# The order of two sets of statistics on VectorE in the recurrent stage of a decoder kernel

### What is the reference?

```python
def step(carry, wx_t):
    h, c, n, m = carry
    raw = wx_t + jnp.einsum('bhd,hdgo->bhgo', h, rk) + b
    ...
    hn = jax.nn.sigmoid(og) * cn / nn
    return ((hn, cn, nn, mn), hn)
...
mu = y.mean(-1, keepdims=True)          # statistics of h, for each head
var = y.var(-1, keepdims=True)
y = (y - mu) * lax.rsqrt(var + EPS) * gnw.reshape(H, DH)
...
for l in range(L):
    x = x + _slstm_layer(_ln(x, ln1_w[l]), ...)   # _ln: statistics of the layer's input
    x = x + _ffn(_ln(x, ln2_w[l]), ff_up[l], ff_down[l])
```

### What does the change do?

The two `bn_stats` on h move ahead of the wait for the layer input and of its `bn_stats` and `bn_aggr`. No operation is added or taken away.

```diff
@@ -506,14 +506,14 @@
                 dve.wait_ge(ct_done, j + 1)
                 nc.vector.scalar_tensor_tensor(out=xst[:].rearrange("p n t -> p (n t)"), in0=ct[:], scalar=1.0, in1=part[:, j % 2, 0],
                                                op0=ALU.add, op1=ALU.mult).then_inc(xs_done, 1)
+                for n in range(HALF):
+                    dve.wait_ge(h_done, HALF * j + n + 1)
+                    nc.vector.bn_stats(head_stat[:, n, :], h[:, n * P:(n + 1) * P].rearrange("p (r d) -> p d r", r=2)).then_inc(gn_stat, 1)
                 reach(dve, x_moved, DMA * j)
                 reach(dve, x_loaded, DMA * j)
                 nc.vector.bn_stats(stat1[:], xr[:, j % XRING, :]).then_inc(ln1_stat, 1)
                 dve.wait_ge(ln1_stat, j + 1)
                 nc.vector.bn_aggr(mv1, stat1[:]).then_inc(ln1_mv, 1)
-                for n in range(HALF):
-                    dve.wait_ge(h_done, HALF * j + n + 1)
-                    nc.vector.bn_stats(head_stat[:, n, :], h[:, n * P:(n + 1) * P].rearrange("p (r d) -> p d r", r=2)).then_inc(gn_stat, 1)
                 dve.wait_ge(growth_log, j + 1)
```

### What does the profiler show before the change?

The page is one execution under the profiler, slowest core; times in us unless marked ns, Lnnn a source line. Parts: engine busy times, 40 slices in busy tenths (PEclk is TensorE's granted clock), DMA queues, the critical chain, the costliest instruction groups (busy, mean ns, idle before and its releaser), DMA issues. The chain is left out here.

```text
span 3620.6 us, 168876 instructions
## 1 busy us (share of the span) xinstructions
PE 3509.0 (97%) x71457; PEld 2344.2 (65%) x71489; DVE 3363.6 (93%) x9400; ACT 3040.9 (84%) x6636; POOL 2307.3 (64%) x2515
## 2 busy tenths in 40 slices
PE   5999999999999999999999986999999999999997
PEld 3666666666666666666666653666666666666665
DVE  8999999999999999999999986999999999999987
ACT  4999999999999999999999983777777777777775
POOL 3777777777777777777777755555555555555552
PEclk9999999999999999999999998999999999999998
DMA  2001222110101000111000100000000000100000
GB/s 84 26 25 26 55 60 57 26 26 25 26 26 26 26 26 26 26 26 26 26 26 26 27 26 27 25 25 25 25 25 25 25 25 25 36 25 25 25 8 10
DMA packets 99981, 104.35 MB, mean 29 GB/s; under 512 B 17297, under 2 KB 95005, under 8 KB 98729
## 3 DMA queue, kind: packets, MB, share of 16 engines
q1 hardware_dynamic: 99224, 93.56, 9.0%
HBM read 48.52 MB, written 17.53 MB: 18 GB/s over the span
## 5 line engine op out<-in xcount | busy, mean ns | idle before, releaser
L572 POOL TENSOR_TENSOR conv_products<-normed_features,conv_taps_by_token 128x256 f32<-128x256 f32 (+1 forms) x837 | 756.5, 918 | 604.2 <-ACT normed_features L355 419.6
L299 PE MATMUL banks<-up_centred,after_cell_features 128*32 128x336 f32 x8928 | 683.7, 446 | 6.6 <-DVE after_cell L534 6.4
L787 POOL TENSOR_TENSOR exps_of_both_halves<-scores 128x256 f32<-128x256 f32 x512 | 404.0, 813 | 275.8 <-ACT scores L1067 273.3
L299 PEld LDWEIGHTS banks<-up_centred,after_cell_features 128*32 128x32 f32 x8928 | 300.2, 109 | 305.5 <-issue 245.2
L306 PE MATMUL banks<-down,hidden_features 112*32 112x256 f32 x6696 | 420.5, 383 | 0.9 <-issue 0.8
L1067 ACT ACTIVATE scores<-scores 128x512 f32<-128x512 f32 x512 | 302.4, 623 | 81.4 <-DVE scores L1218 81.4
L394 ACT ACT_TABLE_LOAD x279 | 358.0, 1283 | 5.0
L373 ACT ACT_TABLE_LOAD x279 | 358.0, 1283 | 5.0
L585 POOL TENSOR_TENSOR conv_partial_sums<-conv_products,conv_partial_sums 128x512 f32<-128x512 f32 x279 | 358.5, 1285 | 0.0
L1218 DVE SCALAR_TENSOR_TENSOR scores<-banks,score_top 128x512 f32<-128x512 f32 x512 | 317.3, 681 | 6.4 <-PE banks L893 2.9
L273 PE MATMUL banks<-recurrent_weights,h_features 64*32 64x256 f32 x8928 | 314.2, 380 | 0.0
(11 more groups left out here) (224 smaller groups left out, 9943.5 us busy)
## 6 DMA issues: line engine op xcount, KB each, us to landing
layer_inputs<-layer_outputs SPq DMA_DIRECT2D x279, 96.0 KB, 2.0
layer_inputs<-in_x SPq DMA_DIRECT2D x280, 32.0 KB, 1.8
x_scratch<-layer_outputs SPq DMA_DIRECT2D x279, 32.0 KB, 2.2
x_tokens<-in_x SPq DMA_DIRECT2D x32, 256.0 KB, 3.0
context_features<-in_ctx SPq DMA_DIRECT2D x32, 256.0 KB, 3.7
layers_out<-x_scratch SPq DMA_DIRECT2D x32, 256.0 KB, 2.8
out<-result SPq DMA_DIRECT2D x64, 128.0 KB, 1.8
up_centred<-in_ff_up SPq DMA_DIRECT2D x1, 2688.0 KB
```

What stands on the lines that cost most here:

```text
L299: mm = nc.tensor.matmul(bank[group(l), b, 0:UP], xmt[:, n, group(l)], up[:, l, n, at:at + UP], start=n == 0, stop=n == HALF - 1, skip_grou ...
L572: return nc.gpsimd.tensor_tensor(prod[:, i:i + n], xnt[:, j % NRING].rearrange("p n t -> p (n t)")[:, None, :].broadcast_to([P, n, HALF * ...
L787: nc.gpsimd.tensor_tensor(psum[:, i % RING, :], pr[:, i % RING, 0:S], pr[:, i % RING, S:2 * S], ALU.add).then_inc(halves_added, 1)
```

### How long did it take before?

| what | value |
|---|---|
| time, median of 3 runs (lowest to highest) | 3622.69 (3621.88 to 3623.4) |
| the profiled execution: its time, its span | 3622.36, 3620.6 |
| busy over the span: PE, DVE, ACT, POOL | 97%, 93%, 84%, 64% |
| busy between 1000 and 1500: PE, DVE, ACT, POOL | 499.08, 483.68, 485.72, 361.80 |
| granted clock of PE between 1000 and 1500 | 1.00 |
| starts of four successive L485, DVE's first operation of a step | 1001.10, 1008.57, 1016.04, 1023.50 |
| mean of one L528 between 500 and 1900 | 0.517 |
| median time from issue to landing, layer_inputs<-layer_outputs | 2.0 |

### What did the forecast say?

PE never idles in an undisturbed step of 7.47 us. Of some 20 slips of 0.52 us, 10.4 us in all, 17 or 18 go: 9 us off 3622.7 gives 3613.7 us, range 3609 to 3620.

### What happened to the run time?

Run time stayed within half a per cent, down by 0.22%.

The changed kernel took 3613.97 us (median of 14 runs, 3611.42 to 3616.55), the kernel before beside it 3622.28 us (14 runs, 3618.4 to 3624.41). The ratio is 0.9978, with a 95% interval of 0.9969 to 0.9986: 8.3 us less. The profiled execution has a span of 3610.2 us (3620.6 before); PE is busy 97% of it, DVE 93%, ACT 84%, POOL 64%, as before.

What follows compares the result with a forecast made beforehand.

Steps and rivals of the forecast that it cites:

- Where the kernel is bound: In an undisturbed step PE never idles and a step takes 7.47 us.
- most steps would not change: In most steps the input is in time, the scales come out at the same moment, and nothing is gained.
- What the gain is: Statistics of h, 0.47 us, run while a late input is on its way, hiding 23 VectorE waits, 9.4 us together.
- Why a short wait costs 0.52 us: VectorE idled 0.26 us ahead of L511; L528 missed its place between two POOL operations; step 7.99 instead of 7.47 us.
- The sum: Of some 20 slips of 0.52 us, 10.4 us in all, 17 or 18 go: 9 us off.
- The count of 20: PE waited 20 times for L534, taken as some 20 slips of 0.52 us.
- What remains of the longest waits: About 0.25 us of the longest layer-input wait stays unhidden and seldom pushes L528 behind POOL.
- The way to a slower kernel: bn_aggr waiting for its bn_stats puts L528 behind POOL's boundary: 279 slips of 0.52 us, 3768 us; slower 0.06.

### Why was the prediction right?

**Where the kernel is bound, and that most steps would not change: right.** The forecast said that the swap is worth nothing in a step whose input is there in time. Undisturbed steps take 7.47 us in both kernels, PE is busy for 499.08 us between 1000 and 1500 before and for 499.34 after, and from the start of L507 to that of L518 it is 1.34 us in both (1010.83 to 1012.17 before, 1011.83 to 1013.17 after).

**What the gain is: right, and shown.** The main cause of the 8.3 us (3622.28 to 3613.97 us) is that some 20 of the 279 layer inputs land late, and the wait for them no longer holds VectorE up: the two bn_stats on h, about 0.49 us together, run meanwhile. VectorE waited 23 times for the layer input before, 9.4 us together, and 3 times after, 0.7 us. The inputs are as late as ever (20 transfers of 3.6 us or more before, 17 after, between 300 and 2000 us). With the order left alone and the statistics taken of a row that is already there, so that nothing waits ahead of them, the kernel took 3614.64 us beside 3622.71 us, the same ratio of 0.9978.

**Why a short wait costs 0.52 us: right.** The forecast said that a delay of VectorE costs nothing up to a point, and then a whole slip, because the normed input L528 misses its place ahead of POOL's sum L582. Over the kernel before, L528 took 0.41 to 0.51 us whenever it started 0.12 us or more ahead of the sum, and 0.90 to 0.97 us when it started 0.01 to 0.09 us ahead; later starts are shorter by as much as they are later, since all end at the same place, 0.15 us behind the sum. So DVE's idle times ahead of L511 from 0.26 to 0.71 us all gave steps of 7.96 to 8.00 us, 19 of them; the four shorter waits left no long step. An operation of 0.20 us added to every step made the normed input 0.06 us later; that cost nothing in some 255 steps, and 0.38 us in 20 where VectorE was a little later for another reason (3628.67 us in all). An added operation of 0.34 us made it 0.17 to 0.20 us later; that cost 0.43 us in 228 steps, while in 37 others it started 0.11 us or more ahead of the sum, got in and took 0.41 us (3716.21 us in all). With this second operation added and POOL's sum held back until the normed input was written, the mean of the normed input fell from 842 to 408 ns, and the kernel took 3674.09 us.

The page "SBUF — State Buffer" of the Trainium skill says in its section "Who interferes with whom" that VectorE in a two-port mode and GpSimd shut each other out for a whole instruction, that the one that issues first goes first, and that a VectorE instruction with two inputs in SBUF contends with a GpSimd instruction that reads SBUF. The trace agrees that a loser waits out the other's instruction: every long L528 ended 0.15 us behind the sum. That the first one wins does not show in the recorded starts: L528 lost although its start is recorded 0.01 to 0.09 us ahead of the sum's. In which mode L528 ran no run here shows. The operation with two SBUF inputs that makes the decay logit (L548 before) agrees as well: with the operation of 0.34 us added and POOL's sum held back it ran into POOL's next sum and took 728 ns instead of 427.

**The sum: right in size, with one term that is off and one left out.** Forecast were some 20 slips of 0.52 us with 17 or 18 gone, 9 us. In the traces 19 steps paid for a DMA wait before and 1 after, so 18 x 0.52 = 9.4 us. The count of 20 was read from PE's waits for L534, and took slips with it that have another cause: three steps, near 78, 477 and 1440 us, have a long L528 behind an idle stretch of 0.4 us between L518 and the log normaliser, and they are there after the change too (near 77, 475 and 1433 us). What the forecast left out is the first step, 9.86 us before and 9.37 after; as it took from 9.06 to 10.05 us in other kernels with the old order, these 0.5 us are not shown to come of the change. The two traced executions lie 10.4 us apart and the medians 8.3, some 16 slips of 0.52 us; the 95% interval of the ratio, 0.9969 to 0.9986, leaves room for 5 to 11 us. That the medians came within 0.3 us of the 3613.7 that were forecast is therefore in part luck; the mechanism does not rest on it.

**What remains of the longest waits: right as a rule.** The forecast said that what the statistics of h can't hide seldom matters. Three waits are left, 0.3 us at most, and one of them, of 0.30 us, cost a step of 7.99 us, since it still carried L528 into POOL's sum. The other two, of 0.16 and 0.20 us, left L528 0.18 and 0.13 us ahead of the sum, and their steps took 7.46 us.

**The way to a slower kernel: it did not come.** It needed bn_aggr, now with nothing between it and L518, to put L528 behind POOL's sum in every step. The 1.34 us above show that the order has no cost in such a step, and L528 starts 0.31 us ahead of the sum in an undisturbed step after (1014.01 and 1014.32), as before (0.32, from 1013.01 to 1013.33).

### What carries over to other kernels?

An engine's mean idle time says little about a wait that strikes rarely. List the iterations by length, and look at what the long ones have in common; here 23 waits of 0.4 us on average stood for 8 us of a loop that looked full. Work that needs nothing from outside belongs between the issue of a transfer and the first wait for it, even where the transfer is nearly always in time. And a small delay can cost more than itself where the next operation must slip in between two operations of another engine: measure the distance to that edge before adding work ahead of it.

### What did the runs show of the hardware?

- The edge is sharp. In the kernel before, L528 went in between POOL's two operations when it started 0.12 us or more ahead of the second (0.41 to 0.51 us), and lost to the second when it started 0.01 to 0.09 us ahead (0.90 to 0.97 us). With an operation of 0.34 us added to every step, six normed inputs started 0.11 us ahead: five took 0.41 us and one 0.99.
- A slip can keep itself going. In that same kernel groups of up to 21 steps in a row had a normed input of 0.41 us, and after a slip step upon step slipped, since POOL's sum then came some 0.1 us earlier in the step (4.67 against 4.76 us).
- The slow transfers of the layer input coincide with transfers on the queues of kind instruction. Of 226 transfers of the kernel before issued between 300 and 2000 us, 39 had no such packet within 4 us behind their issue and landed in 2.1 us or less; all 38 that took 3.1 us or more had one. After the change another 39 had none and landed in 2.4 us or less. This is a correlation of the two traces; no run changed the instruction traffic. Of the 187 transfers before with such a packet, 149 also took less than 3.1 us.
